# A moving average and two local-attention layers on eight cores: taps with states on partitions, the average beside the first blocks, softmax in two halves, new step orders

## The diff under test

- Taps: the states stand on partitions (16 groups of 8 channels x 16 states), 128 powers are grown in 7 doublings on VectorE with the powers squared on GpSimd; one matmul per group against a masked coefficient matrix sums over states for four stretches of 128 taps. The sums and transposes on the old way go, as do the doublings on ScalarE.
- Average: one pair of blocks (256 tokens of one sequence) at a time, `fwda`/`backa` for the first span of a sequence, `fwdb`/`backb` for the second. The second sequence's average is played among the first block steps. Parts of its sums move to GpSimd.
- Warm-up matmuls: 12 groups of 4 (`warmup0` to `warmup11`) at places in TensorE's list, instead of 7 in one go.
- Softmax: even and odd heads are separate steps with semaphores of their own (maxima, exponentials, transposes, copies, values). The norm of q is multiplied in on GpSimd ahead of the score, where it was the scale of the exponential. Both copies of the transposed probabilities are on ScalarE; one was on VectorE.
- The window mask is added by four 64-row matmuls per block instead of two; b2 is a row of w2; rotations wait for the squares instead of the other way round; each engine plays a written list of steps of all blocks instead of the slot loop.

The diff, cut to its core and set out function by function:

```diff
-PE_ORDER = [("values", 4), ("mlp_up", 6), ("score", 2), ("transpose_out", 4), ("transpose_in", 0), ("conv_back", 1),
-            ("transpose_p", 3), ("project_qk", 0), ("project_out", 4), ("project_v", 0), ("mlp_down", 6),
-            ("transpose_qk", 1), ("mlp_transpose", 5)]
+PE_ORDER = """
+warmup0 warmup1 warmup2 warmup3 warmup4 taps0 fwda0 tspec0 tspec1 warmup5 backa0 warmup6 fwdb0 warmup7 tin0 warmup8
+qproj0 kproj0 tin1 tbias0 kproj1 backb0 qproj1 warmup9 warmup10 fwda1 tq0 tk0 warmup11 score0 backa1 vproj0 tpe0 tpo0
+fwdb1 tq1 tin2 tk1 valo0 vale0 score1 qproj2 kproj2 vproj1 tin3 tpe1 vproj2 backb1 tpo1 vale1 valo1 tout0 kproj3
+qproj3 wout0 tq2 tk2 tout1 score2 vproj3 wout1 tpe2 tin4 tpo2 vale2 valo2 tk3 tq3 kproj4 score3 qproj4 mt0 vproj4 tpo3
...
+def play(order, steps, issued):
+    for token in order.split():
+        name = token.rstrip("0123456789")
+        steps[name](int(token[len(name):]))
+        issued[name] += 1
...
-            def sum_taps(tile):
-                if tile == 1:
-                    need(dve, grown, 9)
-                    need(dve, grown_act, STATES - DVE_GROWS)
-                if tile >= 2:
-                    need(dve, grown_act, 2 * STATES - DVE_GROWS)
-                cols = slice(tile * P, (tile + 1) * P)
-                last = nc.vector.tensor_reduce(kernel_taps[:, cols], taps[:, :, cols].rearrange("p n t -> p t n"), AX.X, ALU.add)
-                if tile == 0:
-                    last.then_inc(tap0_done, 1)
-                    need(dve, tap0_done, 1)
-                    last = nc.vector.tensor_tensor(kernel_taps[:, 0:1], kernel_taps[:, 0:1], par[:, 4, 0:1], ALU.add)
-                last.then_inc(summed, 1)
+            def grow(j):
+                size = 1 << j
+                need(dve, power_done, j + 1)
+                need(dve, grown, j + 1)
+                nc.vector.tensor_tensor(waves[:, :, size:2 * size], waves[:, :, 0:size],
+                                        powers[:, j, :].unsqueeze(2).broadcast_to([P, GROUPS, size]), ALU.mult).then_inc(grown, 1)
+            def factors(s):
+                need(dve, power_done, DOUBLINGS + 1)
+                need(dve, par_done, 1)
+                nc.vector.tensor_tensor(coef[:, 1, :], coef[:, 0, :], powers[:, DOUBLINGS, :], ALU.mult).then_inc(coef_done, 1)
+                need(dve, power_done, DOUBLINGS + 2)
+                need(dve, coef_done, 1)
+                nc.vector.tensor_tensor(coef[:, 2:4, :], coef[:, 0:2, :],
+                                        powers[:, DOUBLINGS + 1, :].unsqueeze(1).broadcast_to([P, 2, GROUPS]), ALU.mult).then_inc(coef_done, 1)
+                need(dve, coef_done, 2)
+                dve.wait_ge(par_in, 16 * 2)
+                nc.vector.tensor_tensor(spread[:, :, :, :],
+                                        coef[:, :, :].rearrange("p a g -> p g a").unsqueeze(3).broadcast_to([P, GROUPS, TAPS, CHANNELS]),
+                                        choose[:, :].unsqueeze(1).unsqueeze(1).broadcast_to([P, GROUPS, TAPS, CHANNELS]),
+                                        ALU.mult).then_inc(spread_done, 1)
...
-            def transform_back(span):
-                v_read()
-                if span == 0:
-                    pe.wait_ge(back_in, 16 * 2)
...
+            def warmup(n):
+                if n == 0:
+                    pe.wait_ge(init_done, 1)
+                for k in range(WARM):
+                    nc.tensor.matmul(p_s[0:2 * HEADS, 512:512 + 2 * P], minus_half[:, :],
+                                     minus_half[:, 0:1].broadcast_to([P, 2 * P]), start=True, stop=True)
+            def taps(s):
+                t_low_free()
+                pe.wait_ge(grown, DOUBLINGS + 1)
+                pe.wait_ge(spread_done, 1)
+                pe.wait_ge(ident_in, 16 * 2)
+                for g in range(GROUPS):
+                    nc.tensor.matmul(p_t[:, g * TAPS * CHANNELS:(g + 1) * TAPS * CHANNELS], waves[:, g, :],
+                                     spread[:, g, :, :].rearrange("p a c -> p (a c)"), start=(g == 0), stop=True, skip_group_check=True)
+                own = p_t[:, 0:512].rearrange("p (g a c) -> p a g c", g=GROUPS, a=TAPS)[:, 0]
+                nc.tensor.matmul(own, ident[0:1, :], omega[0:1, :].rearrange("p (g c) -> p g c", g=GROUPS),
+                                 start=False, stop=True, skip_group_check=True).then_inc(taps_mm, 1)
...
+            def forward(i):
+                need(pe, ln_done[0], CB * (i + 1))
+                if i == 0:
+                    pe.wait_ge(wave_in, 16)
+                v_free()
+                for f in range(FTILES):
+                    for a in range(2):
+                        last = nc.tensor.matmul(p_v[:, f * P:(f + 1) * P], wave[:, a, f, :], y[:, CB * i + a],
+                                                start=(a == 0), stop=(a == 1))
+                return last
+            def fwda(s):
+                forward(2 * s).then_inc(first_mm, 1)
+            def backa(s):
+                need(pe, first_image, s + 1)
+                backward(0).then_inc(first_back, 1)
+            def backward(c):
+                small_free()
+                if c == 0:
+                    pe.wait_ge(back_in, 16 * 2)
+                for a in range(2):
+                    for f in range(FTILES):
+                        last = nc.tensor.matmul(p_mlp[:, a * P:(a + 1) * P], back[:, f, a * P:(a + 1) * P],
+                                                image[:, c, f * P:(f + 1) * P], start=(f == 0), stop=(f == FTILES - 1))
+                return last
+            def q_free():
+                need(pe, q_rot, issued["qproj"])
+                need(pe, o_done, issued["vale"])
...
-            def score(m, b, l, r):
-                need(pe, qkt_copied, m + 1)
-                need(pe, exp_done, m)
-                if m == 0:
-                    need(pe, combined, 2)
-                    pe.wait_ge(pad_done, N_PAD)
-                    pe.wait_ge(mask_in, 16 * 2)
-                rows = ROWS if b == 0 else WINDOW
-                for a in range(2):
-                    nc.tensor.matmul(p_s[:, a * 512:(a + 1) * 512], mask_q[0:rows, :],
-                                     band[0:rows, :].unsqueeze(1).broadcast_to([rows, PAIRS, P]),
-                                     start=True, stop=False, skip_group_check=True)
-                for p in range(PAIRS):
-                    for v in range(2):
+            def score(m):
+                b = m % BLKS
+                need(pe, even_exp, m)
+                need(pe, odd_exp, m)
+                if m == 0:
+                    pe.wait_ge(mask_in, 16 * 2)
+                    pe.wait_ge(pad_done, N_PAD)
+                for v in range(2):
+                    for a in range(2):
+                        rows = slice(a * WINDOW, (a + 1) * WINDOW)
+                        kind = 1 if b == 0 and v == 0 else 0
+                        nc.tensor.matmul(p_s[v * WINDOW:(v + 1) * WINDOW, a * 512:(a + 1) * 512], eye[rows, :],
+                                         band[rows, kind, :].unsqueeze(1).broadcast_to([WINDOW, PAIRS, P]),
+                                         start=True, stop=False, skip_group_check=True)
+                need(pe, qt_copied, m + 1)
+                need(pe, kt_copied, m + 1)
+                for p in range(PAIRS):
...
+            def tpe(m):
+                need(pe, even_exp, m + 1)
+                t_low_free()
+                for j in range(PAIRS):
+                    last = nc.tensor.transpose(p_t[:, j * P:(j + 1) * P], pS[:, m % 2, j, :], ident[:, :])
+                last.then_inc(even_mm, 1)
+            def vale(m):
+                need(pe, even_copied, m + 1)
+                q_free()
+                values(m, 0).then_inc(even_pv, 1)
...
-            def softmax_exp(m, b, l, r):
-                need(act, bias_done, m + 1)
-                if m == 0:
-                    need(act, image_done, 1)
-                need(act, pt_mm, m - 1)
-                for h in range(HEADS):
-                    j = spot(h)
-                    last = nc.scalar.activation(pS[:, m % 2, j, :], p_s[:, j * P:(j + 1) * P], ACT.Exp,
-                                                bias=nbias[:, m % 2, j:j + 1], scale=rn[:, m % 2, h:h + 1])
-                last.then_inc(exp_done, 1)
+            def exponent(m, a):
+                for j in range(a * PAIRS, (a + 1) * PAIRS):
+                    last = nc.scalar.activation(pS[:, m % 2, j, :], p_s[:, j * P:(j + 1) * P], ACT.Exp, bias=nmax[:, m % 2, j:j + 1])
+                return last
+            def expe(m):
+                need(act, even_max, m + 1)
+                need(act, even_mm, m - 1)
+                exponent(m, 0).then_inc(even_exp, 1)
+            def cpe(m):
+                need(act, even_mm, m + 1)
+                need(act, even_pv, m - 1)
+                nc.scalar.activation(pT[:, m % 2, 0:PAIRS, :], p_t[:, 0:512].rearrange("p (h q) -> p h q", h=PAIRS),
```

(135 more changed lines are left out.)

1053 lines of the change are left out of this document (506 added, 547 removed).

## The computation

```python
...
    def layer(x, wqkv, qs, ksc, wo, lg, lb, w1, b1, w2, b2):            # x: (2 sequences per core, 512, 128)
        h = shift_token(x)                      # the second 64 channels come from the token before
        q, k, v = jnp.split(h @ wqkv, 3, axis=-1)                       # 8 heads of 64
        q, k = l2norm(q) * qs, l2norm(k) * ksc
        q, k = rotary_xpos(q, k)
        o = local_attention(q, k, v)            # window 64: each query sees its block and the one before
        x = x + o @ wo
        h = shift_token(x)
        h = layernorm(h) * lg + lb
        a, g = jnp.split(h @ w1 + b1, 2, axis=-1)
        return x + (a * jax.nn.gelu(g, approximate=False)) @ w2 + b2
...
    def moving_average(x, delta, alpha, beta, gamma, omega):            # x: (2, 512, 128) per core, 16 states
        p, a = jax.nn.sigmoid(delta), jax.nn.sigmoid(alpha)
        q = 1.0 - p * a
        kernel = p * beta * jnp.exp(t * jnp.log(q))                     # t = 0..511
        k = jnp.einsum('dnl,dn->dl', kernel, gamma * math.sqrt(1 / 16))
        return causal_convolution(x, k) + x * omega                     # by FFT in the reference
...
    x = x + moving_average(layernorm(x), ...)
    z = layernorm(x)
    return x + two_layers(z)
```

## Baseline

| what | value |
|---|---|
| time, median of 3 runs | 280.37 us (278.36 to 281.99) |
| span of the profiled execution, slowest core (core 1) | 278.6 us (the other cores 275.1 to 278.4) |
| TensorE matmul busy | 215.0 us, 77% |
| VectorE busy | 192.5 us, 69% |
| ScalarE busy | 157.9 us, 57% |
| GpSimd busy | 156.4 us, 56% |
| DMA | 11.46 MB moved, mean 41 GB/s |

### Its profile

How to read it: one execution, slowest core, us unless ns; L and a number is a source line. 1 busy time by engine, 2 the same in 40 slices (tenths; PEclk the granted TensorE clock), 3 DMA queues, 4 the chain that set the end, 5 groups by cost and what they waited for, 6 DMA issues and landing times. The chain is left out here.

```text
span 278.6 us, 5930 instructions; the slowest of 8 cores (275.1 to 278.6 us)
## 1 busy us (share of the span) xinstructions
PE 215.0 (77%) x2058; PEld 173.4 (62%) x2058; DVE 192.5 (69%) x408; ACT 157.9 (57%) x339; POOL 156.4 (56%) x157
## 2 busy tenths in 40 slices
PE   8618658278477889889889997987989897887544
PEld 2506448156355667677777776876877686677533
DVE  4695994798655777787688687768777677445322
ACT  2068000602384695596696958759687685874211
POOL 3225904558977666775679379568646946203030
PEclk9775896569867999999999999999999999999959
DMA  5987000000121200200030011012002003000000
GB/s 103 287 220 222 0 0 11 1 0 0 28 48 43 45 1 2 64 10 2 15 83 4 5 36 38 2 36 63 2 7 58 18 9 98 2 11 21 10 19 19
DMA packets 13572, 11.46 MB, mean 41 GB/s; under 512 B 6718, under 2 KB 10728, under 8 KB 13544
## 3 DMA queue, kind: packets, MB, share of 16 engines
q1 hardware_dynamic: 13544, 11.09, 16.1%
HBM read 5.78 MB, written 0.52 MB: 23 GB/s over the span
## 5 line engine op out<-in xcount | busy, mean ns | idle before, releaser
L1105 POOL TENSOR_TENSOR rn<-ss,minus_half 128x16 f32<-128x16 f32 x16 | 46.6, 2910 | 16.2 <-DVE ss L923 15.5
L697 ACT ACTIVATE pS<-p_s,nbias,rn 128x128 f32<-128x128 f32 x128 | 46.4, 473 | 0.1
L334 PE MATMUL p_qk<-wqkv,hT 128*128 128x512 f32 x96 | 29.1, 442 | 11.5 <-DVE hT L891 11.5
L1086 POOL TENSOR_TENSOR qk<-t 128x512 f32<-128x512 f32 x16 | 20.4, 1276 | 24.5 <-DVE t L902 24.5
L334 PEld LDWEIGHTS p_qk<-wqkv,hT 128*128 128x128 f32 x96 | 18.3, 205 | 18.9 <-DVE hT L891 15.6
L927 DVE TENSOR_REDUCE nmax<-p_s 128x8 f32<-128x1024 f32 x16 | 19.6, 1224 | 13.0 <-PE p_s L488 13.0
L508 PE MATMUL p_qk<-Vs,pT 128*64 128x65 f32 x256 | 18.0, 223 | 10.7 <-ACT sq L663 10.7
L921 DVE TENSOR_REDUCE ss<-sq 128x16 f32<-128x1024 f32 x16 | 19.5, 1217 | 9.5 <-ACT sq L663 9.5
L898 DVE TENSOR_TENSOR t<-p_qk,tab 128x512 f32<-128x512 f32 x32 | 21.9, 684 | 5.6 <-PE p_qk L334 5.4
L508 PEld LDWEIGHTS p_qk<-Vs,pT 128*64 128x64 f32 x256 | 16.1, 137 | 13.9 <-issue 13.8
L655 ACT ACTIVATE hT<-p_small 128x128 fp32r<-128x128 f32 x16 | 4.4, 276 | 33.9 <-PE p_small L436 33.9
(11 more groups left out here) (116 smaller groups left out, 542.9 us busy)
## 6 DMA issues: line engine op xcount, KB each, us to landing
Vs<-V SPq DMA_DIRECT2D x28, 130.0 KB, 2.4
t<-in_wqkv_dram SPq DMA_DIRECT2D x1, 768.0 KB, 11.0
hidden<-in_wqkv_dram SPq DMA_DIRECT2D x1, 768.0 KB, 5.6
outs<-in_w_dram SPq DMA_DIRECT2D x2, 341.0 KB, 9.2
x<-in_x_dram SPq DMA_DIRECT2D x4, 128.0 KB, 5.3
wave<-in_wave_dram SPq DMA_DIRECT2D x1, 512.0 KB, 6.3
back<-in_back_dram SPq DMA_DIRECT2D x1, 512.0 KB, 6.4
tab<-in_rope_dram SPq DMA_DIRECT2D x1, 512.0 KB, 12.0
```

What stands on the lines that cost most here:

```text
L334: last = nc.tensor.matmul(out, weights(a), moving(b), start=(k == 0), stop=(k == 2))
L697: last = nc.scalar.activation(pS[:, m % 2, j, :], p_s[:, j * P:(j + 1) * P], ACT.Exp, bias=nbias[:, m % 2, j:j + 1], scale=rn[:, m % 2, h: ...
L1086: nc.gpsimd.tensor_tensor(qk[:, m % 2, 0:INNER], t1[:, m % 2, 0:INNER], t2[:, m % 2, 0:INNER], ALU.add).then_inc(q_added, 1)
L1105: nc.gpsimd.tensor_tensor(rn[:, m % 2, :], ss[:, m % 2, :], minus_half[:, :], ALU.pow).then_inc(rn_done, 1)
```

## Forecast, written ahead of the run

The prediction split the time into 57 us ahead of the first projection, about 169 us of block steps and 53 us of drain; 280 - 15 + 8 - 6 - 11 = 256 us, range 240 to 274.

## On the chip

The edit saved 9.0% of the run time.

The kernel after takes 254.99 us (median), the kernel before 281.18 us beside it: the ratio is 0.910, with a 95% interval of 0.902 to 0.919. In the profiled execution the cores take 249.1 to 253.1 us, before 275.1 to 278.6 us.

What follows compares the result with a forecast made beforehand.

Steps and rivals of the forecast that it cites:

- the front: Ahead of the first projection: without VectorE's state sums and ScalarE's doublings, it comes near 42 us, 15 us earlier.
- the transforms pushed among the first blocks: First block steps: five more transforms, 17 us of TensorE, stand there with the warm-ups; half counts, 8 us back.
- the middle: The 15 block steps: finer waits and a written order recover 0.4 us a block, 6 us in all.
- the drain: Behind the last projection: lags of up to 8 slots go, less work is left, 11 us off.
- The estimate of 3.4 us for a transform of a pair: Average: a pair's backward transform takes 3.4 us instead of 3.7, since halving the columns leaves the weight loads.
- The count of the transforms: Average: one forward and one backward transform stay ahead of the first block; five more move among the first block steps.
- to let half of TensorE's work count: First block steps: TensorE had slack, 10.8 us busy of 20, so half of the transforms' 17 us counts: 8 us.
- no other engine was full: Block steps: VectorE loses a copy, ScalarE gains it, GpSimd gains q's scaling; none of them is full.
- The warm-ups: First block steps: warm-up groups stand among them; in the slow case they and the transforms eat the front's gain.
- The way to the other side: Block steps: later values and q scaling make each block wait 1.5 us more (+23 us), about 290 us; slower 0.06.

## Review

### Why the prediction was right, and where its terms missed

The prediction of 256 us met 255 us. The main cause of the gain of 25.5 us (spans of the slowest cores, 278.6 to 253.1 us) is that the first block starts 18.3 us earlier (first projection at 38.7 us for 57.0); the rest is a drain that is 12.9 us shorter, less 5.7 us that the way between costs. The forecast had four terms: -15 us for the front, +8 for the transforms pushed among the first blocks, -6 for the middle and -11 for the drain. They measured -18.3, +3.1, +2.6 and -12.9. So single terms missed by 2 to 9 us, in both directions, and that the sum came within 2 us is luck: the middle came out 9 us worse and the other three together 10 us better.

The cores differ by some us, so the same split as a mean of the eight cores of each profiled execution, by the projections and by the scores (us):

| | before | after | after, whole average ahead | after, old slot lists, squares moved |
|---|---|---|---|---|
| first projection | 54.9 | 37.6 | 61.6 | 37.9 |
| from it to the last projection | 168.7 | 174.2 | 170.0 | 173.2 |
| behind the last projection | 53.0 | 38.9 | 38.0 | 51.1 |
| first score | 72.7 | 55.5 | 77.4 | 63.2 |
| from it to the last score | 169.5 | 167.8 | 165.8 | 165.0 |
| behind the last score | 34.4 | 27.3 | 26.4 | 34.0 |

- Front, forecast 15 us earlier, measured 18.3 (17.3 in the mean). The step was that VectorE's four sums over states, 14.4 us, leave the chain and that only one pair's average stays ahead of the first block. Both hold. With four such sums put back into the new kernel the first projection came 15.7 us later and the time rose from 255.0 to 272.75 us. With the average of both sequences ahead of the first block the first projection came at 60.9 us and the profiled execution took 272.8 us: then less than a third of the gain is left, although the taps are short. The old kernel had less ahead of its first block than that, as it transformed its second span back behind its first projection. In the old kernel the sums alone were worth only about 6 us (first projection at 48.7 us for 54.9, means of cores, with sums of 2 of the 16 states); VectorE then waited 3.0 us for the doublings on ScalarE, which go as well in the new kernel. The estimate of 3.4 us for a transform of a pair was too high; it measured about 2.6. The count of the transforms was short by one: three stand ahead of the first projection and five behind it, but the third, 2.05 us of TensorE, stands beside the norm.
- The deferred transforms among the first blocks, forecast to cost 8 us, cost 3 to 4: from the first to the last projection the new kernel takes 174.5 us, and 171.4 us where the whole average runs first (174.2 and 170.0 in the mean). The step that failed was to let half of TensorE's work count. The five transforms took 11.7 us of TensorE and not 17, and most of that went into gaps: with the whole average ahead TensorE was busy 15.9 us from 60 to 80 us, about the first 20 us of the blocks, and more than 5 us of this were warm-ups. The stretch from which the forecast read the slack (10.8 of 20 us busy, 40 to 60 us) lay ahead of the old kernel's first projection and not among its first blocks; from 60 to 80 us it was busy 13.2 us.
- The middle, forecast to win 6 us by finer waits and written orders, won nothing by the projections. Old lists behind the new front, with the squares in the right place, take 174.7 us from the first to the last projection, the written orders 174.5. The average set aside, the middle takes 2.6 us more than before (171.4 for 168.8; 1.3 in the mean), although the old kernel's middle still held a part of its average. By the scores the way is 1.7 us shorter than before with the deferred average in it (167.8 for 169.5), so how much the middle won hangs on the step by which one splits. The prediction also held that no other engine was full; after the change GpSimd was busy 18.6 of 20 us from 80 to 100 us, with q scaled there as well (32.8 us for q and k over the whole run, 16.7 for k alone before). That this keeps the middle from winning is not shown by a run.
- Drain, forecast 11 us shorter, measured 12.9. That it comes from the lists of steps is shown: with the old lists, lags and orders together, the drain took 50.9 us, with the written orders 39.9. By the scores a part of this lies in the beginning: with the old lists the first score came 7.7 us later and the end behind the last score was 6.7 us longer (means). Lags and order within a slot were not taken apart.
- The warm-ups, which the forecast put among the work that eats into the gain, neither cost nor gain time: with 2 of the 12 groups the time is 254.83 us, though the granted clock falls from 0.83 to 0.67 between 40 and 60 us. The Trainium skill says of this clock ("TensorE: Matmul & The Clock Gate", section "The HAM clock gate") that the slow level is the default and that activity releases it; the trace agrees (with the sums put back 0.50 in the stretch after TensorE had idled 8.2 us, 1.00 in the busy middle). Here the time doesn't follow the clock: with few warm-ups TensorE waited 4.3 us for the average's products and 4.1 us for the shifted x, so it had to wait for others there.
- The way to the other side was a longer chain in every block, 1.5 us each, through the q scaling ahead of the score. It didn't come about: from the first projection to the first score it takes 17.9 us, before 17.8 (means). A slow outcome was near for another reason: with the same steps in the old slot lists the kernel took 320.66 us, because VectorE's rotations waited 59.8 us for squares that stood behind the exponentials.

What stays open: whether the softmax in two halves earns anything by itself, and what the q scaling on GpSimd, the copies on ScalarE and the four mask matmuls cost or give, as no run took any of them back alone.

### What to carry to other kernels

Split the span at the first and the last piece of the steady work: a change of the start or of the drain passes to the end almost whole, while work pushed from the start in among waiting steps can be cheap (24 us of start for 4 us of middle here, in the mean of the cores). Split by a second step too: what one step shows as drain, another shows as a late first piece. When a step's dependency is turned round (rotation after square instead of square after rotation), look at where its producer stands in its engine's list; one wrong place was worth about 53 us. A higher clock in the trace is not yet time: first see whether TensorE is what the stretch waits for.

### What the runs showed of the hardware that was not expected

An addition or subtraction on VectorE with both inputs in SBUF took 0.69 us or over three times as much, depending on GpSimd. VectorE and then GpSimd in the kernel before, and VectorE and then GpSimd in the kernel after (start us, us):

```profile
27.60 2.48 DVE L792 TENSOR_TENSOR pS<-p_t,spectra 128x512 f32<-128x512 f32 x4
30.12 2.29 DVE L797 TENSOR_TENSOR pT<-pS 128x512 f32<-128x512 f32 x1
32.33 2.82 DVE L798 TENSOR_TENSOR pT<-pS 128x512 f32<-128x512 f32 x1
```

```profile
27.05 2.49 POOL L1055 TENSOR_TENSOR wqkv<-t,wqkv 128x512 fp32r<-128x512 f32 x2
29.51 5.09 POOL L1068 TENSOR_TENSOR tab<-tab,t 128x1024 f32<-128x1024 f32 x2
```

```profile
26.12 1.57 DVE L916 TENSOR_TENSOR image<-waves 128x512 f32<-128x512 f32 x1
...
58.43 0.69 DVE L916 TENSOR_TENSOR image<-waves 128x512 f32<-128x512 f32 x1
```

```profile
24.63 2.51 POOL L1147 TENSOR_TENSOR wqkv<-wqkv_in,wqkv 128x512 fp32r<-128x512 f32 x2
```

The second combination ends 0.6 us behind GpSimd's two table products (35.2 and 34.6 us), the addition of the kernel after 0.6 us behind GpSimd's weight products (27.7 and 27.1 us), and the four products with one input in PSUM just before take 0.62 us each beside a busy GpSimd. The Trainium skill ("SBUF — State Buffer", section "Who interferes with whom") says that a VectorE instruction with two SBUF inputs contends with a GpSimd instruction that reads SBUF; the trace agrees. The 0.9 us that the addition of the kernel after lost (1.57 us for 0.69) stands in the chain ahead of the first projection, so there GpSimd's weight preparation does count.

The exponential with a scale per partition from a tensor took 472 ns, with a constant scale 378 ns, both with a bias from a tensor; the rows of the tiles pS of before and after:

```profile
L697 ACT ACTIVATE pS<-p_s,nbias,rn x128: 449/472/503, 78.4 to 250.4; 128x128 f32<-128x128 f32 x128
```

```profile
L751 ACT ACTIVATE pS<-p_s,nmax x128: 359/378/461, 59.9 to 227.9; 128x128 f32<-128x128 f32 x128
```

Twice as many mask matmuls took less time. A block's two of 65 rows by 128 columns took 0.61 us before, its four of 64 by 64, 0.40 us each, take 0.41 us together, so they overlap (before, two of 64 rows took 0.60 us at a granted clock of 1.00 as well, at 95.2 us):

```profile
74.03 0.61 PE L479 MATMUL p_s<-band,mask_q 65*128 65x512 bf16 x2 [2.17 <-ACT kT L687]
```

```profile
57.76 0.41 PE L552 MATMUL p_s<-band,eye 64*64 64x512 bf16 x4
```
